# A Chebyshev graph kernel: other places for the pairs of blocks, the turn and the second use in the third sweep

### What is the reference?

```python
def cheb(x, L, w, bias):                 # K = 3
    T_prev, out = x, x @ w[0]
    T_curr = L @ x
    out = out + T_curr @ w[1]
    for k in (2, 3):
        T_next = 2.0 * (L @ T_curr) - T_prev
        out = out + T_next @ w[k]
        T_prev, T_curr = T_curr, T_next
    return out + bias
def second(x, A):
    outer = 0.01 * sum(x * (A @ x), axis=1, keepdims=True)
    return 1.0 - 0.1 * x - outer
x = layernorm(x + cheb(x, adj, weights, bias))      # (x - mean) / sqrt(var + 1e-5)
x = layernorm(x + second(x, adj))
```

### What does the change do?

It alters the order of the items in rows 5 to 15 of the third sweep and the places of the second use and of the carried sum; no work is added or taken out. In rows up to 8 all pairs yielded by the row before are late (before: half of them); in rows 9 to 14 half of them still wait for the next row. Early pairs stand behind the first split block, not behind the second. From row 8 on the late pairs stand together behind the last split block; in rows 5 to 7 they still alternate with it. The second use stands ahead of the third split block in rows with early pairs and ahead of the fourth in rows without; before, ahead of the third in all.

```diff
--- before.py
+++ after.py
@@ -36,6 +36,10 @@
 AHEAD, AHEAD_FROM = 8, 3
 
 AGAINS = 13, 15, 14, 12
+
+LATE_TO = 9
+
+MERGED_FROM = 8
 
 ALONE = 10, 11
 
@@ -268,13 +272,15 @@
     waiting = yielded(3)
     for r in range(5, nb):
         new = yielded(r - 1)
-        n_late = len(new) if r == nb - 1 else len(new) // 2
+        n_late = len(new) if r == nb - 1 or r < LATE_TO else len(new) // 2
         late, early = new[:n_late], waiting
         waiting = new[n_late:]
         before = lower(r)
-        items = before[:2] + early + before[2:r - 1] + late[0::2] + before[r - 1:] + late[1::2] + [diagonal(r)]
-        row = Row(DOWN3, r, items, rows[-1], turn_at=1, post_at=1, again_at=items.index(before[2]))
-        row.carry_at = items.index(before[4]) + 1
+        items = before[:1] + early + before[1:r - 1] + (before[r - 1:] + late if r >= MERGED_FROM else
+                                                        late[0::2] + before[r - 1:] + late[1::2]) + [diagonal(r)]
+        again = 1 if len(early) >= 3 else 2 if early else 3
+        row = Row(DOWN3, r, items, rows[-1], turn_at=1, post_at=1, again_at=items.index(before[again]))
+        row.carry_at = items.index(before[again + 1]) + 1
         rows.append(row)
     return rows
```

### What did one profiled run look like?

One profiled execution on the slowest core, in us unless ns is written; L12 is line 12 of the kernel. 1 busy time (PEld: TensorE's weight loads), 2 busy tenths in 40 slices (PEclk: granted clock), 3 DMA queues, 4 the chain that ended last, 5 costly groups with the idle time before them and its releaser, 6 DMA issues.

```text
span 1666.7 us, 18532 instructions
## 1 busy us (share of the span) xinstructions
PE 1628.1 (98%) x7380; PEld 1037.5 (62%) x7380; DVE 1073.0 (64%) x1142; ACT 821.2 (49%) x879; POOL 134.2 (8%) x135
## 2 busy tenths in 40 slices
PE   8999999999999999999999999999999999999986
PEld 5444455565766777688888886556555665676432
DVE  1123334555767787788988987866666766777257
ACT  1112233444656665677777775544444554555111
POOL 0100000000011123000000000211111111000000
PEclk8999999999999999999999999999999999999999
DMA  9999999999999999999999996999999999999997
GB/s 394 411 421 429 427 429 427 427 428 426 428 427 427 426 372 363 353 356 375 375 378 376 375 380 265 408 402 412 410 422 421 421 421 421 421 421 421 421 422 299
DMA packets 76165, 668.26 MB, mean 401 GB/s; under 512 B 8496, under 2 KB 10672, under 8 KB 10928
## 3 DMA queue, kind: packets, MB, share of 16 engines
q1 hardware_dynamic: 73744, 664.96, 97.8%
q10 hardware_dynamic: 2336, 2.13, 0.4%
HBM read 664.96 MB, written 2.10 MB: 400 GB/s over the span
## 4 chain that ended last, share of the span: by engine, by line
PE 86%; DMA 11%; DVE 2%; ACT 1%; issue 0%; SPq 0%; DVEq 0%
PE acc L818 18%; PE acc L820 18%; PE acc L822 17%; PE acc L834 12%; DMA a_ring<-a_blocks 11%; PE spare L847 6%; PE side L847 3%; PE side L834 2%; PE spare L945 2%; PE spare L818 1%; DVE a_low L1033 1%; PE spare L822 1%; PE spare L820 1%; PE turned L891 1%; PE turned L847 1%; PE spare L834 1%
## 5 line engine op out<-in xcount | busy, mean ns | idle before, releaser
L1033 DVE TENSOR_TENSOR a_low<-a_ring,a_high 128x1024 fp32r<-128x1024 f32 x718 | 881.2, 1257 | 228.8 <-ACT a_high L620 214.9
L620 ACT ACTIVATE a_high<-a_ring 128x1024 fp32r<-128x1024 f32 x718 | 743.9, 1057 | 338.7 <-PE acc L822 226.1
L818 PE MATMUL acc<-a_high,operand 128*128 128x512 f32 x1320 | 524.9, 398 | 4.9 <-DVE a_low L1033 4.9
L820 PE MATMUL acc<-a_low,operand 128*128 128x512 f32 x1320 | 515.6, 391 | 0.0
L822 PE MATMUL acc<-a_high,operand 128*128 128x512 f32 x1320 | 515.0, 390 | 0.0
L834 PE MATMUL acc<-a_ring,raw 128*64 128x512 f32 x676 | 308.2, 603 | 3.8 <-DMA a_ring<-a_blocks 3.8
L834 PE MATMUL side<-a_ring,raw 128*64 128x512 f32 x656 | 305.9, 604 | 0.0
L818 PEld LDWEIGHTS acc<-a_high,operand 128*128 128x128 f32 x1320 | 248.3, 188 | 88.4 <-issue 20.3
L822 PEld LDWEIGHTS acc<-a_high,operand 128*128 128x128 f32 x1320 | 248.3, 188 | 53.6
L820 PEld LDWEIGHTS acc<-a_low,operand 128*128 128x128 f32 x1320 | 248.3, 188 | 48.8
L834 PEld LDWEIGHTS acc<-a_ring,raw 128*64 128x64 f32 x676 | 85.0, 137 | 151.9 <-issue 145.4
(11 more groups left out here) (102 smaller groups left out, 810.4 us busy)
## 6 DMA issues: line engine op xcount, KB each, us to landing
a_ring<-a_blocks SPq DMA_DIRECT2D x383, 1024.0 KB, 9.9
a_ring<-a_blocks SPq DMA_DIRECT2D x124, 2048.0 KB, 17.0
a_ring<-x_halves SPq DMA_DIRECT2D x2, 1024.0 KB, 13.1
out<-total ACTq DMA_DIRECT2D x7, 256.0 KB, 9.5
a_ring<-a_blocks SPq DMA_DIRECT2D x2, 512.0 KB, 16.5
out<-total ACTq DMA_DIRECT2D x2, 128.0 KB, 1.7
sq<-weights SPq DMA_DIRECT2D x2, 64.0 KB, 3.0
bias_all<-bias ACTq DMA_DIRECT2D x1, 32.0 KB, 3.4
```

What stands on the lines that cost most here:

```text
L620: act.activation(a_high[:, n % HALVES, :], a_ring[:, b.slot, part], ACT.Copy).then_inc(s_high, 1)
L818: nc.tensor.matmul(bank, rounded, a_high[:, n % HALVES, part], start=first and t == 0, stop=False, skip_group_check=True)
L820: nc.tensor.matmul(bank, rounded, a_low[:, b.slot, t * wide:(t + 1) * wide], start=False, stop=False, skip_group_check=True)
L1033: nc.vector.tensor_tensor(a_low[:, b.slot, part], a_ring[:, b.slot, part], a_high[:, n % HALVES, :], ALU.subtract).then_inc(s_low, 1)
```

### How long did it take before?

| | |
|---|---|
| median of 3 runs | 1667.17 us (1665.58 to 1668.93) |
| profiled execution, its own time | 1668.51 us |
| its span | 1666.7 us |
| PE busy | 1628.1 us (98%) |
| DVE busy | 1073.0 us (64%) |
| ACT busy | 821.2 us (49%) |
| read from HBM | 664.96 MB, 400 GB/s over the span |
| chain that ended last | PE 86%, DMA 11%, DVE 2%, ACT 1% |

### Did it help?

Change in run time: +0.54%.

| | before | after |
|---|---|---|
| median | 1667.48 us (1665.58 to 1668.93, 5 runs) | 1676.36 us (1674.60 to 1679.80, 5 runs) |
| ratio to before | | 1.0054, 95% interval 1.0043 to 1.0065 |
| profiled execution, its own time and span | 1668.51 us, 1666.7 us | 1679.80 us, 1678.0 us |

The forecast was 1674 us (1666 to 1679), slower with 0.70. The profiled execution of after is the longest of its five, so what the trace shows is nearer to 11 us than to the 8.9 us of the medians. Ratios are estimated from the executions at the usual clock, so they can differ from the quotient of two medians by up to 0.0005, and they leave out one slow execution (2245.92 us at a granted clock of 0.683, of the kernel in experiment 3).

A forecast was written before the change was run, and what follows sets the result against it. Transfers bound the end, and TensorE's freeing of ring slots held them back before about row 8. Losing 10.5 us instead of 4, 6.5 us more and perhaps 1 us besides, gave 1674 us, range 1666 to 1679.

The forecast's parts named there:

- The prediction's mechanism: Rows 6 to 9: without an early pair, TensorE waits for a_low behind VectorE's post, 10 us in all.
- the transfers as the limit from about row 8 on: From about row 8 a 1.05 MB block arrives every 2.49 us (421 GB/s) whatever TensorE does.
- TensorE's freeing of ring slots: Rows 5 to 8: slots come free only when TensorE is done, holding transfers to 403 to 411 GB/s, about 4 us lost.
- the tail would keep its length: Behind row 15: the tail keeps its loads and its length.
- 2.5 us in four rows: Rows 6 to 9, third split block: its first half is ready at about 1139.3, TensorE done at 1136.79; 10 us together.
- 1.39 us for one half of `a_low`: Behind VectorE's post, which ends at 1137.97: making half of the next a_low takes 1.39 us.
- up to 2.8 us for slots that come free a row earlier: Two pairs more by the end of row 8 could win back up to 2.8 us.
- 6.5 us more of lost transfer ahead of row 10: Rows 5 to 9: TensorE needs 182.4 us, 69 blocks need 171.9 us of transfer; 10.5 us lost instead of 4.
- perhaps 1 us more: Row 9: its last split run ends with the ring at its fullest, perhaps 1 us more lost.
- 182.4 us forecast: TensorE's time for rows 5 to 9: about 32.5 + 30.7 + 37.0 + 43.2 + 39.0 us.
- The strongest way to the other side: VectorE's waits much shorter than 2.5 us or hidden, transfers kept at 421 GB/s: 1664.5 us; chance of faster 0.15.

The follow-up runs named there:

- experiment 3: The changed kernel with the second use one split block earlier in rows without early pairs: 1669.37 us against 1667.21, ratio 1.0013.

### Why was the prediction right, and which terms it mis-sized?

**The main cause is shown.** The prediction's mechanism was that moving the pairs of raw blocks a row earlier leaves nothing behind which VectorE's work could hide, and it held. In rows 6 to 9 of the third sweep no pair is left between the turn (transposition) of the row before and the third split block, so TensorE waits for VectorE, which first posts the row (normalises it to y, 3.9 us) and only then makes `a_low`, the operand of the next split block. The trace of the changed kernel has this wait four times, 2.30 us each, 9.2 us. With VectorE's post cut to 1.0 us in the changed kernel and TensorE's order untouched the kernel took 1666.86 us against 1667.21 (ratio 0.9993), where the change as it is took 1676.36 us (1.0054); the same cut in the kernel before changed nothing (1.0005). That VectorE takes its instructions strictly in their order is in the Trainium skill too (TensorE: Matmul & The Clock Gate, section "Architectural detail: the array is 16× 32×32, not 1× 128×128"); this trace agrees, with the next `a_low` right behind the last operation of the post (1114.21 to 1114.64 us) and none ahead of it.

**What bounds the kernel.** The prediction took the transfers as the limit from about row 8 on, and TensorE's freeing of ring slots as the limit of the transfers ahead of that. It held: after the change only 66 blocks were issued in 179 us where 71 were before, and the time lost by the transfers against their full rate here (421 GB/s) grew by 10.4 us, beside 10.1 us more of span from the post of row 2 on. TensorE's own lateness was larger: from the post of row 2 to that of row 15 it took 543.5 us against 530.6, 12.9 us more, and 2.8 us of that did not reach the end. The finishing work of VectorE is pushed into the last transfers, and the chain of the changed kernel ends through VectorE (5% of it, 2% before). That cost nothing that shows: in the last 70 us of the span the transfers moved 349 GB/s before and 351 GB/s after, and the prediction's claim that the tail would keep its length holds.

**The size of the wait.** Forecast 2.5 us in four rows, measured 2.30 in four rows: 9.2 instead of 10 us. The forecast took 1.39 us for one half of `a_low`, the spacing in a run of four; from the end of the post to TensorE's next matmul it was 1.18 us (1114.64 to 1115.82).

**The term that was missed: the clock.** The prediction had no term for the clock behind the gaps. In both traces of the changed kernel the granted clock fell behind the first and the fourth wait from full speed (2.4 GHz) to its lower level (1.2 GHz; 0.50 in the first trace from 1116.5 to 1119.5 us): eight or nine matmuls at a spacing of 0.43 us instead of 0.23, in the first trace 1.57 and 1.58 us, together 3.2 us. 9.2 + 3.2 = 12.4 us, of the 12.9 us by which TensorE was late at the post of row 15. Waits of 1.16 us (in the changed kernel with the second use of four rows one split block earlier, and in the kernel before with only the late counts changed) and of 1.49 us (in the changed kernel with the late counts of before) were followed by no fall. The Trainium skill (TensorE: Matmul & The Clock Gate, section "What's actually happening") says that full clock is granted for recent activity and that the moment of a change isn't tied to the kernel's own start; that the same wait was followed by a fall in two places and by none in the other two agrees with it. That they were the same two places in both executions does not speak for it, and two executions don't decide this.

**What the earlier pairs give back.** The prediction allowed up to 2.8 us for slots that come free a row earlier. With the late counts changed alone in the kernel before, TensorE stood for four waits of 1.16 us, 4.6 us, and the transfers lost 5.5 us against 421 GB/s over 1076 to 1255 us, where before lost 4.3; the time moved from 1668.05 to 1668.55 us. In its trace TensorE was 4.8 us late at the post of row 15 and the span from the post of row 2 on 1.8 us longer. So some 3 us of lateness did not reach the end in that kernel, as 2.8 us did not in the changed one; how much of it the earlier slots gave was not separated from what vanishes from row 8 on, where the transfers set the pace. With the waits taken away by the short post, the transfers of the changed kernel lost 3.4 us over the same stretch where before lost 4.3, 0.9 us less, and the net gain in time was 0.07%, within the interval. It stays open whether there is a gain.

**The sum.** The prediction had 6.5 us more of lost transfer ahead of row 10 and "perhaps 1 us more", 1674 us. In the trace the transfers lost 8.9 us more over 1076 to 1255 us (13.2 against 4.3) and 1.4 us more behind it. The step that was too small is TensorE's time for rows 5 to 9, 182.4 us forecast and 185.5 measured: the clock's 3.2 us were not in it, the four waits were 0.8 us too large in it, and 0.7 us is not explained. Measured were 1676.4 us in one series and 1679.6 against 1668.1 us in another. The second lies above the upper end of the forecast, 1679 us, so that the first stayed within it with a term missing is in part luck. The strongest way to the other side, that the waits would be short or hidden, did not come about: every wait was at nearly its full length, and little of it was hidden.

The four runs of the second series are slower than all but one of the first; the trace doesn't tell why. It ran on another chip than the kernels with the short post, and the kernel before was 0.8 us slower there too. Whether the fastest executions had fewer clock falls was not seen.

### What carries over to other kernels?

When independent work is moved away from a place, ask what it covered there: here one pair (3.58 us) ahead of the third split block, with the second split block ahead of it, hid a 3.9 us chain on another engine, and it was this cover, not the balance of the rows, that the move cost. Look for what else could stand in the gap: the second use of the diagonal block, put ahead of the third split block, needs only the end of the same chain. It cut the wait from 2.30 to 1.16 us and took the kernel from a ratio of 1.0054 to 1.0013. A gap in front of a busy TensorE should be costed with the clock behind it: two of four gaps of 2.30 us were followed by a stretch at half speed that cost 1.6 us more each.

### What did the runs show of the hardware that was not expected?

Behind a gap of only 2.30 us TensorE's granted clock could fall, 0.6 to 1.1 us after work had started again: in the first trace from the third or fourth matmul behind the gap, for eight or nine matmuls, and then it was back at full speed with no pause in between. That followed the same two of four equal gaps in two executions, and gaps of 1.16 and 1.49 us were followed by none in three other kernels. The changed kernel with its waits taken away stood at 1.00 over the whole stretch.

The transfers showed a wait of TensorE only some microseconds later: from 1112 to 1118 us of the changed kernel, the stretch around its first wait, they ran at 429 GB/s on loads already issued, and from 1118 to 1121 us, when it was at work again, their share fell to 0.42 and their rate to 164 GB/s.
